# One-hots of two segment sums moved from VectorE to ScalarE, and attention weights read from PSUM

**Profiler page.** How to read it: one execution, slowest core, us unless ns; L and a number is a source line. 1 busy time by engine, 2 the same in 40 slices (tenths; PEclk the granted TensorE clock), 3 DMA queues, 4 the chain that set the end, 5 groups by cost and what they waited for, 6 DMA issues and landing times.

```text
span 6526.3 us, 121671 instructions
## 1 busy us (share of the span) xinstructions
PE 4276.9 (66%) x29923; PEld 3572.8 (55%) x29924; DVE 3581.7 (55%) x9931; ACT 995.0 (15%) x2386; POOL 3662.0 (56%) x3402
## 2 busy tenths in 40 slices
PE   1367777777777777539947773667766766666750
PEld 0255555555555555428847673556655555555540
DVE  6567777777777777750041116444444444444447
ACT  0211212121212121100020001111111111111121
POOL 4377777777777777300000002777777777777700
PEclk9655555555555555569978896888888888888875
DMA  3244444444444444235508871444444443334300
GB/s 86 69 105 105 108 104 107 103 109 103 109 102 110 102 108 103 70 109 198 196 0 345 336 295 49 101 103 102 99 101 101 99 102 97 101 99 102 98 6 20
DMA packets 551383, 743.82 MB, mean 114 GB/s; under 512 B 326894, under 2 KB 421654, under 8 KB 532359
## 3 DMA queue, kind: packets, MB, share of 16 engines
q1 hardware_dynamic: 442665, 516.06, 25.1%
q0 software_dynamic: 108512, 225.86, 15.0%
HBM read 640.04 MB, written 101.48 MB: 114 GB/s over the span
## 4 chain that ended last, share of the span: by engine, by line
POOL 33%; PE 26%; issue 16%; DVE 14%; DMA 7%; DVEq 2%; ACT 1%; POOLq 1%; SPq 1%; ACTq 0%
POOL work L689 25%; PE PS L903 8%; PE PS L885 8%; POOL work L668 7%; DMA region<-adj 4%; PE PS L840 3%; PE PS L815 3%; DMA work<-tab_proj,idx 2%; DVE ACC L1350 2%; PE PS L852 1%; PE PS L870 1%; POOL work L633 1%; PE PS L809 1%; DVE region L1294 1%; DVE region L1088 1%
## 5 line engine op out<-in xcount | busy, mean ns | idle before, releaser
L689 POOL DMA_INDIRECT work<-tab_ps,idx x1664 | 1682.0, 1011 | 1851.3 <-DMA tab_ps<-region 1344.5
L668 POOL DMA_INDIRECT work<-tab_proj,idx x1664 | 1914.7, 1151 | 625.1 <-issue 490.9
L885 PE MATMUL PS<-work,X 128*128 128x138 f32 x3328 | 998.4, 454 | 252.4 <-DVE ACC L1350 248.0
L885 PEld LDWEIGHTS PS<-work,X 128*128 128x128 f32 x3328 | 794.1, 321 | 442.8 <-DVE ACC L1350 222.0
L959 PE MATMUL PS<-work,region 128*128 128x128 f32 x3328 | 608.6, 339 | 628.6 <-DVE ACC L1635 606.8
L959 PEld LDWEIGHTS PS<-work,region 128*128 128x128 f32 x3328 | 526.9, 241 | 676.2 <-DVE ACC L1635 652.0
L903 PE MATMUL PS<-region 128*128 128x96 bf16 (+1 forms) x7203 | 723.8, 264 | 151.4 <-DMA region<-adj 136.0
L1618 DVE TENSOR_TENSOR PS<-work,PS 128x512 f32<-128x512 f32 x416 | 289.3, 695 | 970.7 <-DMA work<-tab_ps,idx 962.0
L903 PEld LDWEIGHTS PS<-region 128*128 128x128 bf16 x7203 | 659.9, 156 | 215.3 <-issue 116.5
L840 PE MATMUL PS<-region 128*128 128x98 bf16 x3328 | 743.2, 359 | 3.5
L1350 DVE TENSOR_TENSOR ACC<-ACC,PS 128x138 f32 x1664 | 481.8, 290 | 166.3 <-issue 111.0
(11 more groups left out here) (279 smaller groups left out, 4553.1 us busy)
## 6 DMA issues: line engine op xcount, KB each, us to landing
region<-adj SPq DMA_DIRECT2D x147, 1568.0 KB, 8.2
adj<-X SPq DMA_DIRECT2D x416, 196.0 KB
X<-place_rows SPq DMA_DIRECT2D x208, 256.0 KB
work<-place_rows SPq DMA_DIRECT2D x208, 256.0 KB
work<-in_edge_attr SPq DMA_DIRECT2D x1664, 32.0 KB
work<-tab_proj,idx POOLq DMA_INDIRECT x1664, 2.7
work<-tab_ps,idx POOLq DMA_INDIRECT x1664
X<-masks SPq DMA_DIRECT2D x52, 96.5 KB
```

What stands on the lines that cost most here:

```text
L668: nc.gpsimd.indirect_dma_start(out=rows_in[:, k, 0:XW], out_offset=None, in_=tab_proj, in_offset=bass.IndirectOffsetOnAxis(ap=idx[:, k % U ...
L689: nc.gpsimd.indirect_dma_start(out=edge_got[:, q, PLACE[j], :], out_offset=None, in_=tab_ps, in_offset=bass.IndirectOffsetOnAxis(ap=idx[:, ...
L885: mm = nc.tensor.matmul(message_bank(j), D[:, k % 8, :], rows_in[:, k, :], start=True, stop=True)
```

**Timings so far.**

- time, median of 3 runs (lowest to highest): 6536.41 us (6530.03 to 6536.56)
- the profiled execution: time / span: 6528.11 us / 6526.3 us
- attention pass: about the first 18 of the page's 40 slices of 163 us
- edge pass: about slices 25 to 38
- busy: TensorE / VectorE / GpSimd / ScalarE: 4276.9 / 3581.7 / 3662.0 / 995.0 us
- ScalarE, one 128x512 silu from PSUM (L1047): 597 ns
- ScalarE, one 128x128 copy in SBUF (L1012): 302 ns
- ScalarE, copies of one batch in the attention pass (L997, L1000, L1003): 483, 245 and 489 ns
- ScalarE, copy of one batch in the edge pass (L1040): 367 ns

**Task.**

```python
# layer 0, attention (N = 6250, H = 4 heads of C = 32)
x_proj = (x @ W_gat.T).reshape(N, H, C)
e = leaky_relu(a_src[src] + a_dst[dst])
alpha = segment_softmax(e, dst, N)
agg = segment_sum(alpha[:, :, None] * x_proj[src], dst, num_segments=N)
...
# layer 3, edge features
msg_in = concatenate([x[src], x[dst], edge_features], -1)
messages = silu(msg_in @ W1 + b1) @ W2 + b2
aggregated = segment_sum(messages, dst, num_segments=N)
```

**Change tried.** The one-hot that is multiplied with the messages (attention pass) and the one with the silu outputs (edge pass) are made by ScalarE in place of VectorE: four activations give the distance |row - place| of each step as bf16, and one activation for the batch gives relu(1 - distance). The attention weights of a chunk are copied once into a free PSUM bank, and the multiplication of the gathered rows reads them there. One scratch buffer now shares its space with another (`zl = zz`).

```diff
+        dist = hop.take(BATCH * P, BF16).rearrange("p (j c) -> p j c", j=BATCH)
-        zl = hop.take(2 * UNROLL * H).rearrange("p (a t h) -> p a t h", a=2, t=UNROLL)
+        zl = zz
...
+        edge_dist = late.take(BATCH * P, BF16).rearrange("p (j c) -> p j c", j=BATCH)
...
+        bank_p = PS[:, 0, P:2 * P].rearrange("p (t h) -> p t h", h=H)
...
 # ScalarE, attention pass
+            def message_onehot(i, q):
+                n = i * 16 + q
+                if not early_batch(i, q, 2):
+                    act.wait_ge(s_gseg, 2 * (n - 1))
+                if not early_batch(i, q, 1):
+                    act.wait_ge(s_D, n)
+                for j in range(BATCH):
+                    nc.scalar.activation(dist[:, j, :], iota[:], ACT.Abs, bias=dloc[:, bass.ds(n * BATCH + j, 1)], scale=-1.0).then_inc(s_dist, 1)
+                act.wait_ge(s_dist, BATCH * n + BATCH)
+                nc.scalar.activation(D[:, q % 2 * BATCH:(q % 2 + 1) * BATCH, :], dist, ACT.Relu, bias=1.0, scale=-1.0).then_inc(s_D, 1)
-            run_batches(act, ((8, chunk_scores), (1, copy_columns)), None, 16)
+            run_batches(act, ((8, chunk_scores), (1, copy_columns), (12, message_onehot)), None, 16)
...
 # ScalarE, edge pass
+            def edge_onehot(i, q):
+                n = i * IN_BODY + q
+                if not early_batch(i, q, 4):
+                    act.wait_ge(s_eseg, n - 3)
+                if not early_batch(i, q, 1):
+                    act.wait_ge(s_hot, n)
+                for j in range(BATCH):
+                    nc.scalar.activation(edge_dist[:, j, :], iota[:], ACT.Abs, bias=dloc[:, bass.ds(n * BATCH + j, 1)], scale=-1.0).then_inc(s_edist, 1)
+                act.wait_ge(s_edist, BATCH * n + BATCH)
+                nc.scalar.activation(hot[:, q % 4], edge_dist, ACT.Relu, bias=1.0, scale=-1.0).then_inc(s_hot, 1)
-            run_batches(act, ((0, store_features), (1, silu)))
+            run_batches(act, ((0, store_features), (1, silu), (1, edge_onehot)))
...
 # VectorE, attention pass
-            def message_onehot(i, q):
-                if not early_batch(i, q, 2):
-                    dve.wait_ge(s_gseg, 2 * (i * 16 + q - 1))
-                at = i * 2 * UNROLL + q * BATCH
-                v.tensor_tensor(D[:, q % 2 * BATCH:(q % 2 + 1) * BATCH, :], across(iota[:], BATCH), free(dloc[:, bass.ds(at, BATCH)], P),
-                                ALU.is_equal).then_inc(s_D, 1)
-
...
                 if q % CHUNK == 0:
                     dve.wait_ge(s_p, c + 1)
+                    half = q // CHUNK
+                    v.tensor_copy(bank_p, rows_in[:, half * UNROLL:(half + 1) * UNROLL, P:P + H]).then_inc(s_bankp, 1)
+                    dve.wait_ge(s_bankp, c + 1)
                 m = rows_in[:, q * BATCH:(q + 1) * BATCH, :]
                 x = m[:, :, 0:P].rearrange("p j (h c) -> p j h c", h=H)
-                p = m[:, :, P:P + H].unsqueeze(3).to_broadcast([P, BATCH, H, C])
+                p = bank_p[:, q % CHUNK * BATCH:(q % CHUNK + 1) * BATCH, :].unsqueeze(3).to_broadcast([P, BATCH, H, C])
                 v.tensor_tensor(x, x, p, ALU.mult).then_inc(s_msg, 1)
...
-                              (12, message_onehot), (4, next_indices)), loads, 16)
+                              (4, next_indices)), loads, 16)
...
 # VectorE, edge pass
-            def edge_onehot(i, q):
-                if not early_batch(i, q, 4):
-                    dve.wait_ge(s_eseg, i * IN_BODY + q - 3)
-                v.tensor_tensor(hot[:, q % 4], across(iota[:], BATCH), free(dloc[:, bass.ds(i * UNROLL + q * BATCH, BATCH)], P),
-                                ALU.is_equal).then_inc(s_hot, 1)
-
...
-                              (2, edge_onehot), (4, add_step(3))), loads)
+                              (4, add_step(3))), loads)
```

More of the change, by code:

```diff
@@ L322, in gnn @@
         s_p = sem("weights_ready")
+        s_bankp = sem("weights_in_bank")
         s_msg = sem("messages_ready")
         s_D = sem("onehot_ready")
+        s_dist = sem("distances_ready")
+        s_edist = sem("edge_distances_ready")
         s_gseg = sem("message_sums_ready")
@@ L747, in sums_bank @@
             return PS[:, 6 + k % 2, 0:w]
+        bank_p = PS[:, 0, P:2 * P].rearrange("p (t h) -> p t h", h=H)
+        bank_iota = PS[:, 0, 0:P]
         def message_bank(j):
```

**Effect.** Faster: a run takes 3.7% less time than it did.

The changed kernel takes 6292.8 us (median of 4 runs, 6286.26 to 6296.73), the kernel before 6533.22 us beside it: a ratio of 0.963, 95% interval 0.9616 to 0.9649, or 240 us less.

The account below looks back on a forecast made before the run. The prediction took GpSimd's gathers to pace both passes. It summed 75 us from the edge pass and 135 us from the attention pass (150 less 15) to 210 us, forecasting 6325 us, range 6230 to 6450.

Parts of the forecast that it names:

- The gathers bound both passes, and two SBUF inputs hold them up: Both passes: GpSimd's gathers set the pace; a VectorE operation with two SBUF inputs delays gathers, 1.28 us against 0.94 us.
- The prediction's rule: Both passes: a VectorE operation with two SBUF inputs seems to hold up a gather that starts under it.
- 75 us from the edge pass: Edge pass: taking the one-hot out of VectorE returns 75 us of the 100 us its gathers lose.
- 150 us from the attention pass's gathers, as twice the edge pass's: Attention pass: removing the one-hot and the messages' second SBUF operand returns 150 us; the two window one-hots stay.
- 15 us given back by ScalarE: Attention pass: ScalarE's one-hots stand behind its chunk waits, so TensorE sometimes waits for them; 15 us taken off.
- The price of the work: ScalarE, per batch: four 128x128 operations and one 128x512, 4 x 0.30 + 0.60 = 1.8 us.
- The sum: Whole kernel: 75 + 135 = 210 us gained, giving 6325 us.
- The feared opposite: Attention pass: late ScalarE one-hots make TensorE the pace, 3 us in each of 52 chunks, 6590 us; slower given 0.08.

**Why the prediction was right.**

The main cause of the outcome: a GpSimd gather that begins while a VectorE operation with two SBUF inputs runs is held until that operation ends, and before the change gathers set the pace of both passes. The change took one such operation per batch out of the edge pass and two out of the attention pass. The mean gather fell from 1.151 to 1.018 us in the attention pass and from 1.011 to 0.952 us in the edge pass, over 1,664 gathers each 221 and 98 us. Of these 82 us came back as waits of GpSimd in the attention pass. The time fell by 240 us, from 6533.2 to 6292.8 us.

- **The gathers bound both passes, and two SBUF inputs hold them up.** Right, and shown three ways. With the weights alone in PSUM, VectorE having no less to do, the kernel took 6439.7 us. With the attention pass's one-hot still on VectorE but reading one of its inputs from PSUM as well, it took 6277.7 us, though the operation lasted 684 ns as before. With the old one-hot added to the changed kernel's edge pass for no purpose, it took 6391.9 us, 99 us more. The Trainium skill says in "SBUF — State Buffer", section "SBUF: two separate sides", that VectorE operations with two SBUF inputs and GpSimd operations that read SBUF exclude each other on a shared pair of ports; the trace agrees, with 1.23 us on average in the edge pass for a gather that begins under such a one-hot and 0.94 us for one that begins under no VectorE operation. The prediction's rule is too narrow in one point: a bf16 compare with one SBUF tensor, 0.35 us long, held gathers up as well, to 1.00 to 1.09 us where the one-hot behind it read PSUM.
- **75 us from the edge pass.** Low: 98 us. The prediction put the lost time at 100 us and left a quarter of it to other causes; nearly all of it was the one-hot's, since the gathers came down to 945 ns in the middle of the pass, where the undisturbed one is 0.94 us.
- **150 us from the attention pass's gathers, as twice the edge pass's.** Low: 221 us. The messages' weights put into PSUM alone were worth 91 us of gather time, and the row 0..127 of the one-hot put there too another 165 us. The one-hot had more than its own length behind it: it ran right after a bf16 compare, and a gather that began under the compare was held through both, 1.51 us on average and 1.01 us once the one-hot was gone.
- **15 us given back by ScalarE.** This is the term that was most mis-sized: 82 us. The price of the work was about right: ScalarE's busy time per batch rose from 198.22/171 = 1.16 us to 528.74/181 = 2.92 us, 1.8 us as forecast. The mechanism was the forecast one as well: the one-hots stand in ScalarE's list behind its waits for a chunk. Between 1000 and 2000 us TensorE waited 22 times for a one-hot, 1.19 us on average, once in nearly every chunk, and each time for the first one-hot that ScalarE made after its 6.1 us wait for the chunk's running maximum. What was missed is the other direction: ScalarE's copy that opens a chunk also stands behind the one-hots. Before, that copy waited for the chunk's last gather and began 1.8 us after its instruction ended (median); with the change it begins 8.2 us after it, straight behind a one-hot. Between 1000 and 2000 us ScalarE's one-hot operations are 7.1% of the chain of work that ended last (5.6% and 1.5%), and gathers are not among its named lines. How the 82 us divide between the two directions was not isolated. With the one-hot on VectorE and one input in PSUM, GpSimd waited 12 us for TensorE instead of 115 us, and all ahead of the edge pass gained 260 us instead of 144 us.
- **The sum.** 6325 us was forecast and 6292.8 us measured; the terms missed in opposite directions (75 for 98, 150 for 221, 15 for 82), so it is in part luck that the sum of 210 us came nearer to 240 us than its parts. The feared opposite, ScalarE delaying its one-hots so far in each chunk that TensorE and not the gathers paces the attention pass, did set in, but at 82 us or 1.6 us per chunk, and not beyond all that the gathers return. Its price does not follow from its own terms: 3 us in each of 52 chunks beyond all that the gathers return is 156 us above the time before, about 6692 us and not 6590 us.

Because the attention pass stopped being bound by gathers, the PSUM half of the change bought nothing beside the other: without the PSUM copy of the weights, the kernel with ScalarE's one-hots took 6287.4 us (ratio 0.9611 to 0.9643 against 0.9616 to 0.9649). Its gathers were 35 us longer in all, and GpSimd's idle time 39 us shorter.

Two things stay open. The attention gathers averaged 1.018 us with ScalarE's one-hots and 0.997 us with the one-hot on VectorE; why the remaining operations hold them up less there was not isolated. And the edge pass was not tried with an input in PSUM. What is left to gain from the attention gathers lies mostly in the two window one-hots, which the change left alone: between 300 and 2750 us of the changed kernel the gathers that began under them took 85 us more than undisturbed ones, of 125 us for all.

**What to carry to other kernels.**

Where GpSimd's gathers set the pace, price a VectorE operation by what it holds up, not by its length: count in the timeline how long a gather takes that begins under each kind of operation. One of two inputs moved to PSUM removed the hold-up at the same 684 ns and added nothing to another engine, which, with the weights in PSUM in both kernels, was worth more ahead of the edge pass (260 us) than moving the work to ScalarE (144 us). When a pacing engine is relieved, look for the next loop, since a second relief in the same pass may then bring nothing, as it did here.

**What was not expected of the hardware.**

- The hold-up leaves the rest of the gather whole. In the edge pass before (4050 to 6200 us) the 313 gathers that began 0.05 to 0.575 us into the two-input one-hot ended 0.81 to 0.83 us after it. The 12 that began in its first 0.025 us took 0.94 us, as if undisturbed, and the one-hot lasted 0.72 to 0.74 us in place of 0.68 us.
- It runs on across operations: a gather that began under a bf16 compare of 0.35 us took 1.66 us when a two-input operation came right behind, and 1.03 us, ending 0.81 us after the compare, with the same operation reading one input from PSUM. The compare holds up a gather by itself, with one SBUF tensor as input.
- VectorE's multiply and compare of 128x512 f32 cost the same from PSUM as from SBUF: 674 against 678 ns, 684 against 682 ns.
- Four ScalarE activations of 128x128 in a row show 397 ns each but overlap: the timeline of the kernel after has them in 1.29 us together.

```profile
1254.77 1.29 ACT L1037 ACTIVATE X<-iota,dloc 128x128 bf16<-128x128 f32 x4
```
